# Biases of three row-wise products written into PSUM by ScalarE instead of multiplied in by TensorE

## The chip, the cores and the metric

One core of a Trainium2 chip. The metric is the device time of one execution in microseconds (us). Times are compared with the kernel before on the same chip; lower is better.

## The reference

Four layers of a graph network over 100000 nodes of 64 features and 50000 edges sorted by target. Each layer normalizes its input row by row, clips it at zero, and adds a result to x:

```python
h = relu(layernorm(x)); x = x + two_hops(h)                  # gather and segment sums
h = relu(layernorm(x)); x = x + (normalized_sum(h @ W) + b)  # layer 1
h = relu(layernorm(x)); x = x + (relu((h + agg) @ W1.T + b1) @ W2.T + b2)          # layer 2
h = relu(layernorm(x)); x = x + mlp([h, aggregated messages])  # layer 3, update: relu(. @ uW1 + ub1) @ uW2 + ub2
```

A node that is no edge's target gets its layers 1 to 3 from its own row alone, with no gather. The kernel works this out for all nodes (the "dense" work) and later overwrites the rows of the nodes with edges. The biases in question are b (layer 1), b2 (layer 2) and ub2 (layer 3).

## The kernel before, in words

**Stages.** The kernel is one program with an instruction stream for each engine, synchronized by counting semaphores. It sorts and indexes edges, runs two hops, then the dense stage, then a last stage for the nodes with edges. Only the dense stage holds work that the change alters, apart from three small loads at the start.

**Tiling of the dense work.** A tile is 128 partitions by G = 14 rows of 64 features (W = 896 fp32 values in each partition). There are 56 tiles in two lanes, q = 0 and 1, so 28 steps. Each lane has one PSUM tile, mm[q], of 1024 fp32 values in each partition: two banks of 512. Through it pass, one after the other, all of a tile's layers: the rows are turned (transposed) into mm, copied to SBUF by ScalarE, multiplied back into mm, and so on. Layer 1 (h1) is turn, copy, product with wg, sum "x2". Layer 2 (h2) is turn, copy, wide product with w2a, relu with its bias in ScalarE (line 1427), product with w2b, sum "x3". Layer 3 (h3) is turn, copy, two wide products (even and odd rows) with a relu each, product with u2, sum "out". The sums are VectorE's (L1942, L1945, L1950); they read mm together with a tile in SBUF.

**The three row-wise products** go through the helper `by_row` (line 1032). For each bank it first issues a matmul that writes the bias into PSUM (line 1040: rows3, a 128x128 bf16 matrix, times the bias row split into three bf16 parts, up to 512 columns), then 7 products (layers 1 and 2) or 14 (layer 3) that add onto it (line 1042). Layer 3 uses the two banks apart, 448 columns in each. An fp32 product is two records in the trace, so x14 means 7 products. The same helper serves the gathered ("source") tiles on the PSUM tile tp and the last stage; these are not changed.

**Order of work.** All 28 steps are software-pipelined in passes written out by hand (`one_pass`, once for each engine): a pass holds the second half of step l (h2 of lane 0, h3 of both lanes) and the first half of the next step j (h1 of both lanes, h2 of lane 1). Each engine runs its list in order. Passes come in three kinds: 14 with gathers by GpSimd of node rows for layer 1 (k = 0), 2 with none, 12 with gathers for layer 2 and a source product (k = 1). GpSimd issues 14 gathers for each of two tiles in a pass. In the first kind a gather waits for the store of the previous tile's rows (h, line 685, after `source_normal`, L2003, in VectorE's list).

**ScalarE's list** in a pass is squares (L1403, L1325), square roots (L1411, L1330), copies (L1419) and relus (L1427), 28 of its own for the dense work. In it the relu of the odd rows of lane 1 stands ahead of the square roots of layer 1, lane 0, and of layer 3, lane 0.

The semaphores are counted by keys (`Ticks`): `copied`, `hidden` (relus), `product`, `second` (last products of layers 2 and 3), `taken` (sums). A product of `dense_first` waits for `copied`, one of `dense_back` for `hidden`.

Of the kernel before, what the change touches and what calls it, by code (L numbers as in the profile page):

```python
# [5 lines left out]
P = 128  # L6
N = 100000
E = 50000
D = 64
# [5 lines left out]
G = 14  # L15
# [5 lines left out]
W = G * D  # L21
HB = G // 2
# [14 lines left out]
ALU = mybir.AluOpType  # L37
# [116 lines left out]
def gnn(nc, x, src, dst, edge_attr, edge_weight, W1g, b1g, W2a, b2a, W2b, b2b, mW1, mb1, mW2, mb2, uW1, ub1,  # L154
        uW2, ub2, out):
    ctx = ExitStack()
    with ctx:
# [42 lines left out]

        bias = sb("bias", [P, 4, 512], BF16)
        bcol = sb("bcol", [P, 3])
        BG, B2, BM, BU = range(4)
# [169 lines left out]
        s_fixpart = sem("first_node_sums_ready")  # L373
        WEIGHTS = 12 + 4 + 4 * 3 + 4

# [48 lines left out]
        class Dense:  # L424
# [14 lines left out]
                           [("h2", 0), ("h3", 1), ("h3", 0)])  # L439
            copied = Ticks(sem("dense_copied"), [("h2", 0), ("h3", 1), ("h3", 0), ("h1", 1), ("h1", 0), ("h2", 1)],  # L440
                           [("h2", 0), ("h3", 1), ("h3", 0)])
            product = Ticks(sem("dense_product"), [("h2", 0), ("even", 1), ("odd", 1), ("even", 0), ("h1", 1), ("odd", 0),
                                                   ("h1", 0), ("h2", 1)],
                            [("h2", 0), ("even", 1), ("odd", 1), ("even", 0), ("odd", 0)])
            hidden = Ticks(sem("dense_hidden"), [("h2", 0), ("even", 1), ("odd", 1), ("even", 0), ("odd", 0), ("h2", 1)],
                           [("h2", 0), ("even", 1), ("odd", 1), ("even", 0), ("odd", 0)])
            second = Ticks(sem("dense_second"), [("h2", 0), ("h3", 1), ("h3", 0), ("h2", 1)],
# [106 lines left out]
        def _(sp):  # L554
# [30 lines left out]
            for j, v in enumerate((b1g, b2b, mb2, ub2)):  # L585
                for p in range(3):
                    sp.dma_start(bias_f[p:p + 1, j, :].rearrange("p (r d) -> p r d", d=D),
                                 v.rearrange("(p r d) -> p r d", p=1, r=1).broadcast_to([1, 512 // D, D])).then_inc(s_weights, 16)
            with nc.allow_non_contiguous_dma(reason="bias columns"):
                for o, v in ((bcol[lo, 0:1], b2a), (bcol[hi, 0:1], b2a), (bcol[:, 1:2], mb1), (bcol[:, 2:3], ub1)):  # L590
                    sp.dma_start(o, v.rearrange("(d p) -> d p", p=1)).then_inc(s_weights, 16)
# [419 lines left out]
        def _(pe):  # L1011
            def turn(o, blocks, signal, key):
# [4 lines left out]
                signal.raise_by(t, key)  # L1017

            def product(o, weights, src_, b, extra=None, signal=None, key=None):

# [11 lines left out]
            def by_row(o, sources, weights, k, signal, key):  # L1032
# [11 lines left out]
                signal.raise_by(t, key)  # L1044


            pe.wait_ge(s_asked, 1)
# [105 lines left out]
            def dense_turn(j, n, q):  # L1153
                if j is None:
                    dn.turned.skip(pe, (n, q), idle_pass[0])
                    return
                pe.wait_ge(*dn.rows.at(j, (n, q)))
                if n == "h1" and not (isinstance(j, int) and j == 0):
                    pe.wait_ge(*dn.taken.at(j - 1, ("out", q)))
                turn(mm[q], [flat(lane_h[q])[:, c * P:c * P + P] for c in range(HB)], dn.turned, (n, q))  # L1160

            def dense_first(j, q):
                if j is None:
                    dn.product.skip(pe, ("h1", q), idle_pass[0])
                    return
                pe.wait_ge(*dn.copied.at(j, ("h1", q)))
                by_row(mm[q], [flat(lane_v[q])], wg[:, :], BG, dn.product, ("h1", q))

# [11 lines left out]
            def dense_back(j, n, q):  # L1180
# [3 lines left out]
                if n == "h2":  # L1184
                    pe.wait_ge(*dn.hidden.at(j, ("h2", q)))
                    by_row(mm[q], [flat(lane_z[q])], w2b[:, :], B2, dn.second, (n, q))
                else:
                    pe.wait_ge(*dn.hidden.at(j, ("odd", q)))
                    by_row(mm[q], [flat(lane_z[q]), flat(lane_v[q])], u2[:, :], BU, dn.second, (n, q))

# [130 lines left out]
        def _(act):  # L1321
# [99 lines left out]
            def dense_relu(j, n, q):  # L1421
# [5 lines left out]
                dn.hidden.raise_by(nc.scalar.activation(flat(o), mm[q][:, 0:W], ACT.Relu, bias=bcol[:, k:k + 1]), (n, q))  # L1427

            def source_copy(i, b):
                f = sp_[1]  # L1430
# [3 lines left out]
            def one_pass(k, i, first, j, l, between=None):  # L1434
# [10 lines left out]
                dense_std(j, "l1", 1)  # L1445
                dense_relu(l, "h2", 0)
                dense_square(j, "l1", 0)
                if k is not None:
# [4 lines left out]
                if k is not None:  # L1453
                    ln_stds(sp_[k], i, [0], "l")
                dense_relu(l, "odd", 1)
                dense_std(j, "l1", 0)
                if k is not None:
                    ln_squares(sp_[k], i, [1], "l")
                dense_std(l, "l3", 0)
                dense_copy(l, "h3", 0)  # L1460
                dense_copy(j, "h1", 1)
                if k is not None:
                    ln_stds(sp_[k], i, [1], "l")
                dense_relu(l, "even", 0)
                dense_relu(l, "odd", 0)
                dense_square(j, "l2", 1)
                dense_std(j, "l2", 1)
                dense_copy(j, "h1", 0)
                dense_copy(j, "h2", 1)
                dense_relu(j, "h2", 1)  # L1470

            passes(act, one_pass, None, 0)
# [59 lines left out]
        def _(dve):  # L1532
# [403 lines left out]
            def dense_add(j, n, q):  # L1936
# [9 lines left out]
                else:  # L1946
                    dve.wait_ge(*dn.second.at(j, ("h3", q)))
                    if not (isinstance(j, int) and j == 0):
                        dve.wait_ge(s_dense[q], 16 * j)
                    ins = V.tensor_tensor(lane_o[q].rearrange("p (g s) d -> p s g d", s=2),  # L1950
                                          lane_y[q].rearrange("p (g s) d -> p s g d", s=2),
                                          mm[q][:, :].rearrange("p (s c) -> p s c", s=2)[:, :, 0:HB * D]
                                          .rearrange("p s (g d) -> p s g d", d=D), ALU.add)
                dn.taken.raise_by(ins, (n, q))
# [323 lines left out]
```

## Time and profile before

| | us |
|---|---|
| median of 3 runs | 6347.57 |
| lowest, highest | 6327.03, 6363.79 |
| the profiled execution's own time | 6348.94 |
| its span, first to last instruction | 6347.2 |
| dense stage in it | from about 2320 to 4430 |

The profile has one row for each engine's instructions in order of time. PE is TensorE's matmul and PEld its weight load, DVE is VectorE, ACT ScalarE, POOL GpSimd, SP SyncE. L1040 is line 1040 of the kernel. In a group of rows, the numbers are count, busy time, mean ns of one, and then the idle time of the engine just before these instructions with what ended it. "remote" means that the semaphore was raised at a moment at which the trace has no instruction ending. Ends of matmuls are modelled, so a completion can be later than the row says; a waiting engine's own start tells when it really came.

### The profile page before, as it was taken

To read this page: it belongs to the slowest core of one execution; us is meant where nothing else is said; L and a number is where in the kernel's file an instruction comes from. 1 tells how busy PE (TensorE), PEld (TensorE's weight loads), DVE (VectorE), ACT (ScalarE), POOL (GpSimd) and SP (SyncE) were. 2 spreads that over 40 slices of the span, in tenths; PEclk is the share of its full clock that TensorE was granted. 3 is DMA by queue.
4 is the path that set the end of the run, shared out by engine and by line. 5 is a ranking of instruction groups with operands and counts; after the bars stand their busy time and mean duration, and the time that the engine had idled before them with its cause. 6 is when DMAs were issued, how large, how long until landed. Compare 5 with 4: busy or idle time off the path is not lost. (4 is left out here: it accounts for less than half of the span.)

```text
span 6347.2 us, 66298 instructions
## 1 busy us (share of the span) xinstructions
PE 3726.7 (59%) x17362; PEld 2937.7 (46%) x17474; DVE 3358.9 (53%) x7361; ACT 1782.8 (28%) x3984; POOL 3368.5 (53%) x2947
## 2 busy tenths in 40 slices
PE   3655544552999964545454666665265566656664
PEld 1433333332999953434333444444254455545553
DVE  4433333332555546657565677776565555655561
ACT  2444333331111112223222233332132332323231
POOL 2777777774888863334333245444534545444533
PEclk8666666665555557767777778787677877877786
DMA  4333333323444422212121232222311211221110
GB/s 142 64 64 64 64 64 72 70 51 77 70 70 69 69 34 70 73 65 86 64 75 63 74 106 101 99 106 88 123 49 56 84 49 52 66 74 50 55 51 16
DMA packets 327117, 450.60 MB, mean 71 GB/s; under 512 B 207127, under 2 KB 225021, under 8 KB 326460
## 3 DMA queue, kind: packets, MB, share of 16 engines
q1 hardware_dynamic: 150988, 361.56, 16.0%
q0 software_dynamic: 176000, 87.72, 10.6%
q14 instruction: 96, 0.79, 0.0%
q8 instruction: 33, 0.54, 0.0%
HBM read 271.23 MB, written 212.59 MB: 76 GB/s over the span
## 5 line engine op out<-in xcount | busy, mean ns | idle before, releaser
L851 POOL DMA_INDIRECT ga<-table,isl x784 | 813.5, 1038 | 271.8 <-issue 246.8
L884 POOL DMA_INDIRECT hop<-acc,osl x392 | 643.8, 1642 | 262.6 <-DMA hop<-acc,osl 135.1
L920 POOL DMA_INDIRECT xu<-acc,osl x392 | 617.7, 1576 | 141.7 <-issue 101.9
L1085 PE MATMUL tp<-us,wide 128*128 128x64 f32 x1568 | 341.7, 422 | 528.0 <-DVE us L1712 449.1
L1085 PEld LDWEIGHTS tp<-us,wide 128*128 128x128 f32 x1568 | 336.6, 332 | 545.6 <-DVE us L1712 434.5
L983 POOL DMA_INDIRECT out_x<-acc,osl x392 | 416.2, 1062 | 133.8 <-issue 116.6
L1133 PE MATMUL tp<-us,wide 128*128 128x64 f32 x1568 | 416.8, 422 | 118.0 <-DVE wide L1871 117.2
L1016 PE MATMUL mm<-ident,wide 128*128 128x128 f32 x1176 | 218.9, 349 | 439.9 <-DVE wide L1950 193.1
L1100 PE MATMUL tp<-xw,cc 128*128 128x394 f32 x784 | 406.0, 615 | 115.2 <-ACT found L1364 79.8
L851 POOL DMA_INDIRECT ga<-xu,isl x392 | 393.2, 1003 | 139.0 <-issue 128.7
L851 POOL DMA_INDIRECT ga<-in_x,isl x392 | 398.3, 1016 | 119.8 <-issue 87.8
L1133 PEld LDWEIGHTS tp<-us,wide 128*128 128x128 f32 x1568 | 380.1, 332 | 122.6 <-issue 96.7
L1146 PE MATMUL tp<-acc,wide 128*128 128x64 f32 x1560 | 423.5, 427 | 0.8
L1689 DVE TENSOR_REDUCE st<-ga 128x14 f32<-128x896 f32 x28 | 30.4, 1086 | 738.1 <-DMA ga<-in_x,isl 738.1
L1016 PEld LDWEIGHTS mm<-ident,wide 128*128 128x128 f32 x1176 | 183.8, 184 | 455.5 <-issue 344.8
L1146 PEld LDWEIGHTS tp<-acc,wide 128*128 128x128 f32 x1560 | 372.1, 329 | 20.6 <-ACT acc L1392 5.5
L847 POOL COPY isl<-ptr_i 128x14 int32 (+1 forms) x56 | 47.0, 840 | 627.8 <-DVE us L1959 445.5
L1325 ACT ACTIVATE sq<-xc 128x896 f32<-128x896 f32 x196 | 184.6, 948 | 640.0 <-DVE xc L1692 573.1
L1419 ACT COPY cc<-mm 128x896 f32<-128x896 f32 x168 | 151.0, 906 | 739.1 <-remote 439.2
L1336 ACT COPY vt<-tp 128x896 f32<-128x896 f32 x196 | 176.7, 906 | 553.8 <-PE tp L1016 392.1
L1023 PE MATMUL mm<-cc,u1s 128*128 128x512 f32 x448 | 240.0, 667 | 152.5 <-ACT cc L1419 73.8
L1100 PEld LDWEIGHTS tp<-xw,cc 128*128 128x128 f32 x784 | 141.1, 219 | 365.4 <-ACT found L1364 274.2
(320 smaller groups left out, 8911.4 us busy)
## 6 DMA issues: line engine op xcount, KB each, us to landing
zx<-key_rows SPq DMA_DIRECT2D x56, 896.0 KB, 8.2
wide<-xu SPq DMA_DIRECT2D x84, 448.0 KB
out_x<-wide SPq DMA_DIRECT2D x56, 448.0 KB
table<-acc SPq DMA_DIRECT2D x56, 448.0 KB, 2.4
xin<-xs SPq DMA_DIRECT2D x56, 448.0 KB
wide<-table SPq DMA_DIRECT2D x56, 448.0 KB
xu<-in_x SPq DMA_DIRECT2D x25, 1000.0 KB
hop<-zeros SPq DMA_DIRECT2D x1, 12544.0 KB
```

Source lines behind the costliest of these rows:

```text
L851: nc.gpsimd.indirect_dma_start(o[:, g, :], None, table, bass.IndirectOffsetOnAxis(idx[:, g:g + 1], 0)).then_inc(s, 16)
L884: nc.gpsimd.indirect_dma_start(hop, bass.IndirectOffsetOnAxis(osl[b][:, g:g + 1], 0), acc[b][:, g, :], None, bounds_check=hop_max, oob_is_ ...
L920: nc.gpsimd.indirect_dma_start(xu, bass.IndirectOffsetOnAxis(osl[b][:, g:g + 1], 0), acc[b][:, g, :], None, bounds_check=all_max, oob_is_e ...
L983: nc.gpsimd.indirect_dma_start(out, bass.IndirectOffsetOnAxis(osl[b][:, g:g + 1], 0), acc[b][:, g, :], None, bounds_check=nodes_max, oob_i ...
L1016: t = nc.tensor.transpose(o[0:w, j * P:j * P + P], blk, ident[:, :])
L1023: t = nc.tensor.matmul(o[:, c:c + n], weights, flat(src_)[:, c:c + n], start=True, stop=extra is None)
L1085: t = nc.tensor.matmul(o[:, g * D:g * D + D], equal[b][:, c, (g % 2) * P:(g % 2) * P + P], us[b][:, c, :], start=n == 0, stop=n == 1)
L1100: f.key_row.raise_by(nc.tensor.matmul(tp[1][:, at:at + KEYS], reach[:, g * P:g * P + P], key_steps, start=True, stop=True), ("g", b, g))
L1133: t = nc.tensor.matmul(o, equal_run[:, 2 * q + n, mine:mine + P], us[b][:, 2 * q + n, :], start=n == 0, stop=alone and n == 1)
L1146: t = nc.tensor.matmul(o, equal_run[:, c, 2 * P + mine:3 * P + mine], passed[:, c, :], start=False, stop=n == 1)
L1325: f.squared.raise_by(nc.scalar.activation(full(lane_s[q]), full(lane_c[q]), ACT.Square), (n, q))
L1336: f.copied.raise_by(nc.scalar.copy(flat(vt[b]), tp[b][:, 0:W]), (n, b))
```

## The change

Three bias rows are kept in SBUF in fp32, on all partitions (`bias_row`, three more loads at the start). After the copy of h1, the relu of h2 and the relu of the odd rows, ScalarE waits for its own instruction, then copies the bias, repeated 14 times, over the 896 columns of mm (`dense_seed`). The product then waits for that copy and adds all its blocks onto it (`onto`), with no bias matmul; layer 3 uses 896 columns without a gap. Turned blocks of h1 set the start flag only on the first block in each bank (`turn_once`), so that later matmuls add to all its columns. There are six seeds in a pass.

```diff
+        bias_row = sb("bias_row", [P, 3, D])
...
-        WEIGHTS = 12 + 4 + 4 * 3 + 4
+        WEIGHTS = 12 + 4 + 4 * 3 + 3 + 4
...
+            for j, v in enumerate((b2b, ub2, b1g)):
+                sp.dma_start(bias_row[:, j, :], v.rearrange("(p d) -> p d", p=1).broadcast_to([P, D])).then_inc(s_weights, 16)
...
+            def turn_once(o, blocks, signal, key):
+                for j, blk in enumerate(blocks):
+                    t = nc.tensor.matmul(o[:, j * P:j * P + P], blk, ident[:, :], start=j % 4 == 0, stop=True,
+                                         is_transpose=True, skip_group_check=True)
+                signal.raise_by(t, key)
...
+            def onto(o, sources, weights, signal, key):
+                w = weights.shape[1]
+                for n_src, src_ in enumerate(sources):
+                    for j in range(HB):
+                        at = (n_src * HB + j) * w
+                        t = nc.tensor.matmul(o[:, at:at + w], src_[:, j * P:j * P + P], weights, start=False, stop=True,
+                                             skip_group_check=True)
+                signal.raise_by(t, key)
...
-                turn(mm[q], [flat(lane_h[q])[:, c * P:c * P + P] for c in range(HB)], dn.turned, (n, q))
+                blocks = [flat(lane_h[q])[:, c * P:c * P + P] for c in range(HB)]
+                (turn_once if n == "h1" else turn)(mm[q], blocks, dn.turned, (n, q))
...
-                pe.wait_ge(*dn.copied.at(j, ("h1", q)))
-                by_row(mm[q], [flat(lane_v[q])], wg[:, :], BG, dn.product, ("h1", q))
+                pe.wait_ge(*dn.copied.at(j, ("h1 bias", q)))
+                onto(mm[q], [flat(lane_v[q])], wg[:, :], dn.product, ("h1", q))
...
-                    pe.wait_ge(*dn.hidden.at(j, ("h2", q)))
-                    by_row(mm[q], [flat(lane_z[q])], w2b[:, :], B2, dn.second, (n, q))
+                    pe.wait_ge(*dn.hidden.at(j, ("h2 bias", q)))
+                    onto(mm[q], [flat(lane_z[q])], w2b[:, :], dn.second, (n, q))
...
-                    by_row(mm[q], [flat(lane_z[q]), flat(lane_v[q])], u2[:, :], BU, dn.second, (n, q))
+                    pe.wait_ge(*dn.hidden.at(j, ("odd bias", q)))
+                    onto(mm[q], [flat(lane_z[q]), flat(lane_v[q])], u2[:, :], dn.second, (n, q))
...
+            def dense_seed(j, n, q):
+                key, signal = (n + " bias", q), dn.copied if n == "h1" else dn.hidden
...
+                act.wait_ge(*signal.at(j, (n, q)))
+                row = bias_row[:, ("h2", "odd", "h1").index(n), :].unsqueeze(1).broadcast_to([P, G, D])
+                signal.raise_by(nc.scalar.copy(mm[q][:, 0:W].rearrange("p (g d) -> p g d", d=D), row), key)
...
                 dense_relu(l, "odd", 1)
+                dense_seed(l, "odd", 1)
                 dense_std(j, "l1", 0)
...
                 dense_copy(j, "h1", 0)
+                dense_seed(j, "h1", 0)
                 dense_copy(j, "h2", 1)
                 dense_relu(j, "h2", 1)
+                dense_seed(j, "h2", 1)
...
-                                          mm[q][:, :].rearrange("p (s c) -> p s c", s=2)[:, :, 0:HB * D]
-                                          .rearrange("p s (g d) -> p s g d", d=D), ALU.add)
+                                          mm[q][:, 0:W].rearrange("p (s g d) -> p s g d", s=2, d=D), ALU.add)
```

The other three seeds stand in the same way right behind the relu of h2, lane 0, the copy of h1, lane 1, and the relu of the odd rows, lane 0.

## Rows read from the trace of the kernel before

**Rows 1.** The page's head and its first part: busy time and share of each engine.

```profile
span 6347.2 us, 66298 instructions
...
PE 3726.7 (59%) x17362; PEld 2937.7 (46%) x17474; DVE 3358.9 (53%) x7361; ACT 1782.8 (28%) x3984; POOL 3368.5 (53%) x2947
```

**Rows 2.** Engines, granted clock and DMA by stretch: the two halves of the dense stage.

```profile
2320.00:3430.00 1110.00, 548.32 (x2706) 416.04 (x2737) 693.79 (x1092) 301.25 (x406) 400.45 (x421) 0.74 0.21 70
3560.00:4430.00 870.00, 534.55 (x2711) 406.77 (x2745) 618.31 (x936) 255.92 (x348) 384.05 (x358) 0.78 0.28 99
```

**Rows 3.** Groups by line, whole span: VectorE's three additions that read a biased product.

```profile
L1942 DVE TENSOR_TENSOR wide<-wide,mm 128x896 f32<-128x896 f32 x56 | 60.7, 1083 | 106.4 <-PE mm L1042 60.8 <-remote 45.6
...
L1945 DVE TENSOR_TENSOR wide<-wide,mm 128x896 f32<-128x896 f32 x56 | 60.8, 1085 | 161.9 <-remote 90.4 <-PE mm L1042 71.5
L1950 DVE TENSOR_TENSOR wide<-wide,mm 128x896 f32<-128x896 f32 x56 | 60.7, 1084 | 232.1 <-remote 223.1 <-PE mm L1042 8.8
```

**Rows 4.** Groups by line: ScalarE's copy out of PSUM, and its copy within SBUF.

```profile
L1419 ACT COPY cc<-mm 128x896 f32<-128x896 f32 x168 | 151.0, 906 | 739.1 <-remote 439.2 <-PE mm L1016 295.7 <-issue 4.2
...
L1513 ACT COPY acc<-zx 128x896 f32<-128x896 f32 x28 | 24.8, 934 | 0.0
```

**Rows 5.** Timeline, pass of the first half: one product with bias, granted clock below it.

```profile
2828.71 1.01 ACT L1427 ACTIVATE zx<-mm,bcol 128x896 f32<-128x896 f32 x1 [5.74 <-PE mm L1023]
...
2829.77 0.10 PEld L1040 LDWEIGHTS mm<-bias,rows 128*128 128x128 bf16 x1 [1.80 <-ACT zx L1427]
...
2830.01 1.05 PE L1042 MATMUL mm<-w2b,zx 128*128 128x128 f32 x8
...
2831.06 0.83 PE L1042 MATMUL mm<-w2b,zx 128*128 128x128 f32 x6
...
2831.93 1.09 DVE L1945 TENSOR_TENSOR wide<-wide,mm 128x896 f32<-128x896 f32 x1 [0.55 <-PE mm L1042]
...
2829.00:2832.00 3.00, 2.11 (x16) 1.89 (x16) 2.45 (x4) 2.27 (x3) 0.00 (x0) 1.00 0.29 112
```

**Rows 6.** The same for the product of the other lane, later in the pass.

```profile
2844.39 0.61 PE L1040 MATMUL mm<-bias,rows 128*128 128x512 bf16 x1 [1.10 <-ACT zx L1427]
...
2844.80 1.92 PE L1042 MATMUL mm<-w2b,zx 128*128 128x128 f32 x8
...
2846.50 0.53 PE L1040 MATMUL mm<-bias,rows 128*128 128x384 bf16 x1
...
2846.82 1.49 PE L1042 MATMUL mm<-w2b,zx 128*128 128x128 f32 x6
...
2848.35 1.09 DVE L1945 TENSOR_TENSOR wide<-wide,mm 128x896 f32<-128x896 f32 x1 [4.04 <-PE mm L1042]
...
2844.00:2848.00 4.00, 3.60 (x16) 3.46 (x17) 0.31 (x1) 2.02 (x3) 0.00 (x0) 0.50 0.00 0
```

**Rows 7.** Timeline, late in the same pass, then busy time of the engines there.

```profile
2868.17 1.01 ACT L1427 ACTIVATE cc<-mm,bcol 128x896 f32<-128x896 f32 x1 [3.14 <-PE mm L1023]
...
2871.13 1.67 PE L1042 MATMUL mm<-u,cc 128*128 128x64 f32 x14
...
2893.17 1.09 DVE L1950 TENSOR_TENSOR wide<-wide,mm 128x896 f32<-128x896 f32 x1 [18.23 <-remote]
...
2866.00:2904.00 38.00, 8.22 (x48) 6.66 (x46) 13.70 (x30) 3.20 (x5) 25.97 (x27) 0.63 0.27 84
```

**Rows 8.** Timeline, a pass of the second half.

```profile
3733.49 1.09 DVE L1945 TENSOR_TENSOR wide<-wide,mm 128x896 f32<-128x896 f32 x1 [4.99 <-remote]
...
3747.46 0.34 DVE L1923 RECIPROCAL st<-st 128x14 f32<-128x14 f32 x2 [2.47 <-ACT st L1411]
...
3755.27 1.09 DVE L1950 TENSOR_TENSOR wide<-wide,mm 128x896 f32<-128x896 f32 x1 [5.44 <-remote]
```

**Rows 9.** Timeline of the start: SyncE's last weight, VectorE's first use.

```profile
51.27 0.43 SPq L591 DMA_DIRECT2D bcol<-in_L_gnn_ub  x1
...
66.05 1.23 DVE L1665 CAST cc<-cc 128x2048 bf16<-128x2048 f32 x1
```

More of the change, by code:

```diff
@@ L439, in gnn @@
                            [("h2", 0), ("h3", 1), ("h3", 0)])
-            copied = Ticks(sem("dense_copied"), [("h2", 0), ("h3", 1), ("h3", 0), ("h1", 1), ("h1", 0), ("h2", 1)],
+            copied = Ticks(sem("dense_copied"), [("h2", 0), ("h3", 1), ("h3", 0), ("h1", 1), ("h1 bias", 1), ("h1", 0),
+                                                 ("h1 bias", 0), ("h2", 1)],
                            [("h2", 0), ("h3", 1), ("h3", 0)])
@@ L444, in gnn @@
                             [("h2", 0), ("even", 1), ("odd", 1), ("even", 0), ("odd", 0)])
-            hidden = Ticks(sem("dense_hidden"), [("h2", 0), ("even", 1), ("odd", 1), ("even", 0), ("odd", 0), ("h2", 1)],
-                           [("h2", 0), ("even", 1), ("odd", 1), ("even", 0), ("odd", 0)])
+            hidden = Ticks(sem("dense_hidden"), [("h2", 0), ("h2 bias", 0), ("even", 1), ("odd", 1), ("odd bias", 1),
+                                                 ("even", 0), ("odd", 0), ("odd bias", 0), ("h2", 1), ("h2 bias", 1)],
+                           [("h2", 0), ("h2 bias", 0), ("even", 1), ("odd", 1), ("odd bias", 1), ("even", 0), ("odd", 0),
+                            ("odd bias", 0)])
             second = Ticks(sem("dense_second"), [("h2", 0), ("h3", 1), ("h3", 0), ("h2", 1)],
@@ L1184, in dense_back @@
                 if n == "h2":
-                    pe.wait_ge(*dn.hidden.at(j, ("h2", q)))
-                    by_row(mm[q], [flat(lane_z[q])], w2b[:, :], B2, dn.second, (n, q))
-                else:
-                    pe.wait_ge(*dn.hidden.at(j, ("odd", q)))
-                    by_row(mm[q], [flat(lane_z[q]), flat(lane_v[q])], u2[:, :], BU, dn.second, (n, q))
+                    pe.wait_ge(*dn.hidden.at(j, ("h2 bias", q)))
+                    onto(mm[q], [flat(lane_z[q])], w2b[:, :], dn.second, (n, q))
+                else:
+                    pe.wait_ge(*dn.hidden.at(j, ("odd bias", q)))
+                    onto(mm[q], [flat(lane_z[q]), flat(lane_v[q])], u2[:, :], dn.second, (n, q))
             def source_turn(i, b, first):
@@ L1427, in dense_relu @@
                 dn.hidden.raise_by(nc.scalar.activation(flat(o), mm[q][:, 0:W], ACT.Relu, bias=bcol[:, k:k + 1]), (n, q))
+            def dense_seed(j, n, q):
+                key, signal = (n + " bias", q), dn.copied if n == "h1" else dn.hidden
+                if j is None:
+                    signal.skip(act, key, idle_pass[0])
+                    return
+                act.wait_ge(*signal.at(j, (n, q)))
+                row = bias_row[:, ("h2", "odd", "h1").index(n), :].unsqueeze(1).broadcast_to([P, G, D])
+                signal.raise_by(nc.scalar.copy(mm[q][:, 0:W].rearrange("p (g d) -> p g d", d=D), row), key)
             def source_copy(i, b):
@@ L1446, in one_pass @@
                 dense_relu(l, "h2", 0)
+                dense_seed(l, "h2", 0)
                 dense_square(j, "l1", 0)
@@ L1461, in one_pass @@
                 dense_copy(j, "h1", 1)
+                dense_seed(j, "h1", 1)
                 if k is not None:
@@ L1465, in one_pass @@
                 dense_relu(l, "odd", 0)
+                dense_seed(l, "odd", 0)
                 dense_square(j, "l2", 1)
```

## The prediction

> **What bounds the kernel now.** I read the page's first part first: no engine is busy for more than 59% of the span, and ScalarE, which gets the new work, for only 28% [rows 1]. So nothing is decided by busy time; what counts is whose wait ends last. Then I read the busy time by stretch. In the two long halves of the dense stage VectorE is the busiest engine (693.79 of 1110 us, 618.31 of 870), TensorE is busy about half the time or a little more, ScalarE under a third, and the mean granted clock is 0.74 and 0.78 of 2.4 GHz, so TensorE often works at the lower of its two levels, 0.50 or 1.2 GHz [rows 2]. The loop alternates between VectorE at work and VectorE waiting for a chain through TensorE and ScalarE. Where such a chain ends in a biased product, VectorE's next instruction is one of three additions. In the groups by line the idle time ahead of these is 106.4, 161.9 and 232.1 us, 500 us in all; of it 45.6, 90.4 and 223.1 us ended "remote" [rows 3]. For these 500 us the change counts directly. Elsewhere VectorE comes to the addition with the product already there.
>
> **What one product costs now, and after.** The change takes away two bias matmuls per product, six products per pass, 28 passes, that is 336 matmuls with their weight loads, and adds 168 ScalarE copies of 128x896 from SBUF into PSUM. No row shows that copy. The nearest are a copy out of PSUM, 906 ns, and a copy within SBUF, 934 ns [rows 4]; I take 0.93 us, as both ends agree. Between it and the next instruction lies a hand-off: the relu at 2828.71 ends at 2829.72, and TensorE's weight load begins at 2829.77, 0.05 us later [rows 5]. The product waits for the seed and not for the relu now, so each product starts 0.98 us later. ScalarE's wait for its own instruction ahead of the seed I put at up to another 0.05 us, and take none.
>
> Saved at clock 1.00: the first bias matmul stands between 2829.77 and 2830.01, 0.24 us [rows 5]. At clock 0.50 the two take 2844.80 - 2844.39 = 0.41 us and 2846.82 - 2846.50 = 0.32 us, together 0.73 [rows 6]; the second at full clock is taken as half of that, 0.16, so together 0.40. So **a product on the path is later by 0.98 - 0.40 = 0.58 us at the high clock, by 0.98 - 0.73 = 0.25 us at the low one.** All six on the path in every pass would be 168 x 0.58 = +97 us; all seeds hidden and every saved matmul on the path would be -168 x 0.40 = -67 us. These are the outer bounds of the plain sum.
>
> **Late completions.** A third case matters. The last product of a pass shown starts when the odd rows' relu ends, 2869.18, and its last group of matmuls is recorded to begin at 2871.13 and to take 1.67 us. But VectorE's addition, idle since 18.23 us earlier, starts only at 2893.17, released by "remote" [rows 7]. That is 24.0 us for 30 matmuls (28 and 2 bias ones), 0.8 us each, against 2.2 us for 16 in the undisturbed product [rows 5]. In that stretch GpSimd gathers (25.97 of 38 us busy) and DMA moves 84 GB/s [rows 7]. I don't know what holds TensorE there. If it is paid per instruction, two matmuls less are -1.6 us, and with the seed the product comes 1.6 - 0.98 = 0.6 us earlier. If it lasts until the gathers end, the change is 0. If it isn't per instruction and ends early, it is +0.58. I take -0.6 for this one product, because 0.8 us per matmul is the plainest reading, and 0 for the other late one, in the second half (3733.49, remote after 4.99 us [rows 8]), whose stall is shorter.
>
> **The sum.** I went through one pass of each kind and kept the products for which VectorE stands waiting.
> - 14 passes of the first half: x3 of lane 1 at high clock (VectorE idle 0.55 us ahead of it [rows 5]) +0.58; x3 of lane 0 at low clock (idle 4.04 us [rows 6]) +0.25; x2 of lane 0, of the same kind, +0.25; out of lane 0 [rows 7] -0.6. Together +0.5, x14 = +7 us. The lane-1 products of x2 and out are there about a microsecond before VectorE is; that cover hides their seeds. If it is gone, each costs the 0.25 to 0.58 above, at most 2 x 14 x 0.58 = +16 us.
> - 2 passes between, without gathers and so without stalls: the same four, the last +0.58 twice (both lanes), 0.58 + 0.25 + 0.25 + 1.16 = 2.2, x2 = +4 us.
> - 12 passes of the second half: x3 of lane 0 0; out of lane 1 (idle 5.44 us [rows 8]) between +0.25 and +0.58, so +0.4. Together +0.4, x12 = +5 us. The other four have VectorE's own work as cover, of 0.1 to 1.4 us; gone, at most 4 x 12 x 0.58 = +28 us.
> - Start flags of the turned blocks: the instructions stay the same in number and shape, 0. Layer 3's addition reads 896 columns without a gap, same size, 0 (it takes 1084 ns now, as the two others do [rows 3]).
> - Three more loads on SyncE at the start: one issue takes 0.43 us [rows 9], so 1.3 us of SyncE; VectorE's first use of a loaded row comes at 66.05, 14 us after the issues' end at 51.7 [rows 9], and this hides it: 0, at most +2. GpSimd's queue and the other DMA queues get nothing new.
>
> Together +16, rounded for the own wait of the seed to **+18 us**. The profiled execution took 6348.94 us (span 6347.2 [rows 1]), 0.02% over the median of 6347.57, so both give the same: 6348.94 + 18 = **6367 us**, +0.3%. About 0.5%, 32 us, is what a measurement of this kernel can tell from no change, so my forecast is "same".
>
> **The rivals.**
> *1. Faster: the stalls are paid per instruction throughout.* Then the removed matmuls relieve more than one product. If the remote idle time of the additions shrinks as the matmuls do, by 2 of 30 for out (223.1 x 0.067 = 15 us) and by 2 of 16 for the others (136.0 x 0.125 = 17 us) [rows 3], and the seeds are hidden, it is -32 us. If the two late products of each first-half pass each save 2 x 0.8 us, it is 14 x 3.2 = -45 us. Between them about -40: **6309 us**. For it: those 359 us of remote idle. Against: the seed also stands in these chains, and a stall tied to the gathers' end gives nothing back. Chance 0.26.
>
> *2. Slower: the seed in ScalarE's list delays VectorE's reciprocals.* The seed after the odd relu of lane 1 stands ahead of two square roots. In a second-half pass VectorE waits 2.47 us for such a square root already, at 3747.46, released by ScalarE [rows 8]. Every wait behind that seed grows by 0.98 us. In the pass shown VectorE then stands idle 5.44 us for out of lane 1 [rows 8], so the delay is swallowed; it decides as soon as that later wait is under about 1 us, or when the reciprocals lead to lane 0's next turn, which waits for the rows made from them. With two such delays in a pass, 2 x 0.98 x 28 = +55 us on top of the +18: **6421 us**, +1.1%. Chance 0.22.
>
> *3. Slower: TensorE's clock falls.* TensorE now idles 0.98 us longer ahead of each product. At 1.00 a product takes 2831.93 - 2829.77 = 2.2 us [rows 5], at 0.50 it takes 2848.35 - 2844.39 = 4.0 us [rows 6]. The slow one came after an idle 1.10 us, the fast one after 1.80 us [rows 5, 6], so such a gap alone doesn't bring the clock down; that speaks against it. If one or two products of a pass fell from one level to the other, 1.5 x 1.8 x 28 = +76, with the +18: **6443 us**. Chance 0.10. A rule speaks for this rival: the Trainium skill, "Perfetto Trace Analysis", section Matmul Optimizations, says that the matmul engine "dynamically scales power based on utilization, so it's important that matmuls execute back-to-back in batches". By that rule this change, which puts a ScalarE copy between two batches, would go the way of rival 3, and by the gaps just read it would not.
>
> *That the change doesn't do what it says* (a start flag that drops the seed, say) would leave the same instructions and waits, and so the same time; it needs no chance of its own.
>
> **How the numbers follow.** The forecast has 0.42. Its own range is from +0 (late products give back more) to +44 us (covers gone: 16 + 28), nearly all within 0.5%. From the four cases, as faster / same / slower: forecast 0.05 / 0.32 / 0.05, rival 1 0.21 / 0.05 / 0, rival 2 0 / 0.05 / 0.17, rival 3 0 / 0.01 / 0.09. In sum **faster 0.26, same 0.43, slower 0.31**. The range goes from rival 1's far end with a little of the noise, -54 us, 6295, to nearly rival 3's time, **6440**; what is left out is the low end of rival 1 and half of rival 3.
>
> **What would show it.** In the profile after: 168 ScalarE copies into mm of 0.9 to 1.0 us (ScalarE's busy time +156 us), TensorE's rows of line 1040 fewer by 336, and each first-half x3 product starting about 1 us after its relu's end. The forecast is right if the idle time ahead of the x2 and x3 additions grows by about 0.2 to 0.6 us per pass and that ahead of out hardly changes. Rival 1 shows as out's and x3's remote idle time falling by over 30 us; rival 2 as the waits of the reciprocals for the square roots growing without the additions' waits shrinking; rival 3 as a mean granted clock well under 0.74 and 0.78 in the two halves. The prediction is wrong from the ground if the late completions don't depend on TensorE's matmuls at all but move with GpSimd's gathers: then a pass's length is set by when they start.

## The result and the profile after

The changed kernel takes 6404.76 us (median of 16 runs, 6352.17 to 6438.74) against 6339.32 us before (16 runs beside it): a ratio of **1.0101, 95% interval 1.0075 to 1.0128**, +64 us (48 to 81). The time lies in the range that was given, the ratio lies outside the half per cent of the likeliest case. The profiled execution of after took 6377.28 us, in the lower part of its runs, so the rows below show less of the loss than the medians do.

First the head and busy times, which answer to [rows 1]:

```profile
span 6375.5 us, 66239 instructions
...
PE 3829.4 (60%) x17082; PEld 3026.1 (47%) x17138; DVE 3365.4 (53%) x7361; ACT 1933.0 (30%) x4152; POOL 3367.6 (53%) x2947
```

TensorE has 336 fewer weight loads and 280 fewer matmul records (the trace before holds only 280 records of the 336 bias matmuls), and ScalarE has 168 more instructions and 150 us more to do. No engine is near its limit, as before. But TensorE, with less to do, is busy for 103 us longer. Most of this lies in the two halves of the dense stage; the columns are those of [rows 2], the granted clock third from the end:

```profile
2320.00:3430.00 1110.00, 611.90 (x2517) 463.35 (x2517) 681.04 (x1063) 368.84 (x483) 394.45 (x418) 0.66 0.20 69
3560.00:4430.00 870.00, 549.65 (x2627) 431.39 (x2638) 620.93 (x918) 324.41 (x423) 390.55 (x360) 0.74 0.29 100
```

The clock fell from 0.74 to 0.66 and from 0.78 to 0.74. In the first half TensorE was busy 612 us with 2517 records, where 2706 took 548 us before. Next, two lines of before: the variance sum that waits for a square and the reciprocal that waits for a square root:

```profile
L1917 DVE TENSOR_REDUCE st<-cc 128x14 f32<-128x896 f32 x112 | 120.2, 1074 | 4.2 <-ACT cc L1403 4.2
...
L1923 DVE RECIPROCAL st<-st 128x14 f32<-128x14 f32 x168 | 35.7, 226 | 58.3 <-issue 32.6 <-ACT st L1411 25.3 <-ACTq L102 0.2
```

and the groups by line after that answer to [rows 3], with the seed (L1461), the variance sum (L1957) and the reciprocal (L1963):

```profile
L1461 ACT COPY mm<-bias_row 128x896 f32<-128x896 f32 x168 | 152.8, 909 | 5.3
...
L1957 DVE TENSOR_REDUCE st<-cc 128x14 f32<-128x896 f32 x112 | 120.3, 1075 | 32.7 <-ACT cc L1427 28.4 <-issue 4.2
...
L1990 DVE TENSOR_TENSOR wide<-wide,mm 128x896 f32<-128x896 f32 x56 | 60.9, 1087 | 139.7 <-PE mm L1066 85.8 <-remote 40.9 <-issue 13.0
L1985 DVE TENSOR_TENSOR wide<-wide,mm 128x896 f32<-128x896 f32 x56 | 60.8, 1086 | 142.8 <-PE mm L1066 84.7 <-remote 55.0 <-issue 3.0
L1982 DVE TENSOR_TENSOR wide<-wide,mm 128x896 f32<-128x896 f32 x56 | 60.8, 1085 | 224.8 <-remote 156.8 <-PE mm L1036 31.6 <-PE mm L1066 20.7
...
L1963 DVE RECIPROCAL st<-st 128x14 f32<-128x14 f32 x168 | 35.8, 226 | 62.2 <-ACT st L1435 32.0 <-issue 29.6 <-ACTq L102 0.2
```

The three additions (x2 L1982, x3 L1985, out L1990) wait 507.3 us, before 500.4. The sum hides a trade. What ended "remote" went from 359.1 to 252.7 us, a saving of 106 us, and moved: most of it now stands ahead of x2, no longer ahead of out. What TensorE's own recorded end released went from 141.1 to 222.8 us. The variance sum, which waited 4.2 us for ScalarE before, waits 32.7 us, 28.4 of it for ScalarE. The reciprocals' wait hardly grew, from 58.3 to 62.2 us. A late pass of the kind in [rows 7] shows where the stall sits now:

```profile
2802.24 1.01 ACT L1451 ACTIVATE cc<-mm,bcol 128x896 f32<-128x896 f32 x1 [12.02 <-remote]
...
2803.28 0.91 ACT L1461 COPY mm<-bias_row 128x896 f32<-128x896 f32 x1
...
2804.12 0.94 ACT L1427 ACTIVATE cc<-cc 128x896 f32<-128x896 f32 x1
...
2804.24 3.25 PE L1066 MATMUL mm<-u,zx 128*128 128x64 f32 x14 [11.85 <-ACT cc L1451]
2805.10 1.09 DVE L1957 TENSOR_REDUCE st<-cc 128x14 f32<-128x896 f32 x1 [4.16 <-issue]
...
2807.18 3.11 PEld L1066 LDWEIGHTS mm<-u,cc 128*128 128x128 f32 x14
2807.28 3.19 PE L1066 MATMUL mm<-u,cc 128*128 128x64 f32 x14
...
2810.51 1.09 DVE L1990 TENSOR_TENSOR wide<-wide,mm 128x896 f32<-128x896 f32 x1 [4.33 <-PE mm L1066]
```

ScalarE waits 12.02 us, remote, for the wide product of the odd rows, where before it was VectorE that waited for the last one. Behind the relu stands the seed, and behind the seed the square that VectorE's variance sum waits for (4.16 us). Then the last product, at the low clock and unstalled, takes until 2810.51. So all three of the prediction's rival mechanisms can be seen here at once: a late completion, ScalarE's order, and the clock. The experiments weigh them.

### The profile page after: what moved, and what is told of

The parts are those of the page before. It is cut to its first block and busy times, and to the rows that moved or that the text cites. A ratio compares the mean times of both kernels' runs of the same rounds, so it can differ in the third digit from the quotient of the medians.

```text
span 6375.5 us, 66239 instructions
## 1 busy us (share of the span) xinstructions
PE 3829.4 (60%) x17082; PEld 3026.1 (47%) x17138; DVE 3365.4 (53%) x7361; ACT 1933.0 (30%) x4152; POOL 3367.6 (53%) x2947
## 5 line engine op out<-in xcount | busy, mean ns | idle before, releaser
L1416 ACT ACTIVATE acc<-tp,h 128x64 f32<-128x64 f32 x392 | 101.7, 310 | 721.1 <-PE tp L1169 553.2
L1770 DVE SCALAR_TENSOR_TENSOR cc<-cc,cont,us 128x64 f32<-128x64 f32 x391 | 111.3, 285 | 339.1 <-ACT us L1528 174.8
```

Of the source, the lines that this page charges most:

```text
L1770: ins = V.scalar_tensor_tensor(o(g), prev, factor[:, bass.ds(col + g, 1)], msg(g), ALU.mult, ALU.add)
```

## The experiments

Each ratio is against the kernel before on the same chip. Four kernels ran together each time. The median of the kernel before was 6362 us beside the first four, 6224 beside the next, 6396 beside the last, so times of different groups are not compared directly; clocks and pass times of the dense stage are. Those come from one profiled execution of each kernel.

### First group: the parts with all gathers

**No bias at all.** From the kernel before:

```diff
-                by_row(mm[q], [flat(lane_v[q])], wg[:, :], BG, dn.product, ("h1", q))
+                no_bias(mm[q], [flat(lane_v[q])], wg[:, :], dn.product, ("h1", q))
```

The same for w2b and u2; `no_bias` is `by_row` without line 1040, its first product in each bank with the start flag.

> The kernel before, with the 336 bias matmuls of the three dense products left out and no seed in their place (the first product of each bank sets the start flag; the three biases are missing from the dense rows). Theory W (what counts is the latency of the chain that VectorE waits for): each of four waited products a pass loses 0.40 to 0.73 us, 28 x 4 x 0.55 = -60 us, ratio about 0.990. Theory C (the chip grants TensorE less clock when it has less to do between waits): the mean granted clock of the first half, 0.74 before and 0.66 in the changed kernel, falls to under 0.70 here too, and the ratio is 0.997 to 1.005. Theory O (the seeds delay others in ScalarE's list): no seeds, so no loss; ratio as W says.

Measured: 0.9939 (0.9906 to 0.9971), about -39 us, with a granted clock of 0.71 and 0.74 in the two halves. The clock fell, but not to under 0.70 as theory C has it, and the time fell too, two thirds of what W forecast.

**Seeds and bias matmuls.** From the changed kernel, `onto` replaced by `by_row` with the same waits, and layer 3's addition reading two banks:

```diff
-                    onto(mm[q], [flat(lane_z[q])], w2b[:, :], dn.second, (n, q))
+                    by_row(mm[q], [flat(lane_z[q])], w2b[:, :], B2, dn.second, (n, q))
```

> The changed kernel with all its seeds and waits, but the products begin with their bias matmuls again, which overwrite the seed (layer 3 in two banks as before). Only the seeds' cost is left. Theory W: four waited products a pass x 0.98 us x 28 = +110 us, ratio 1.017. Theory O: +110 and the reciprocals' delay, up to +165, ratio 1.026, and the same waits for square roots as in the changed kernel. Theory C: the clock of the first half is back near 0.74, since the 336 matmuls are there, and the ratio is under 1.010, below the changed kernel's.

Measured: 1.0118 (1.0064 to 1.0172), +75 us, clock 0.69 and 0.77. That is not below the changed kernel's ratio, against C in its strict form, and below W's +110, which lies at the upper edge of the interval. With the first run it adds up within the intervals: -0.6% for the matmuls, +1.2% for the seeds, +1.0% measured for both. The longer wait for a seed alone, with every bias matmul still there, took the clock of the first half from 0.74 to 0.69.

**The seed behind the square roots.**

```diff
                 dense_relu(l, "odd", 1)
-                dense_seed(l, "odd", 1)
                 dense_std(j, "l1", 0)
                 if k is not None:
                     ln_squares(sp_[k], i, [1], "l")
                 dense_std(l, "l3", 0)
+                dense_seed(l, "odd", 1)
```

> The changed kernel with one seed moved in ScalarE's list: that of layer 3, lane 1, stands behind the two square roots (and the source tile's square between them) instead of ahead of them. Theory O: VectorE's waits for those square roots (1.36 and 0.75 us in the passes with gathers) are gone, and with them up to 28 x 0.98 = 27 us of the +65; ratio to the kernel before about 1.006. Theories W and C: the lane 1 product starts up to 1.5 us later, in a chain that has slack; ratio stays 1.010 or grows to 1.012.

Measured: 1.0153 (1.0089 to 1.0218). It is no better and perhaps worse. The groups by line:

```profile
L1990 DVE TENSOR_TENSOR wide<-wide,mm 128x896 f32<-128x896 f32 x56 | 60.9, 1087 | 203.5 <-PE mm L1066 158.7 <-remote 32.5 <-issue 12.3
...
L1963 DVE RECIPROCAL st<-st 128x14 f32<-128x14 f32 x168 | 35.7, 226 | 33.4 <-ACT st L1435 26.9 <-issue 5.9 <-ACTq L102 0.2
```

The reciprocals' idle time is 33.4 us, where it was 62.2 in the changed kernel; but in a second trace of the unaltered changed kernel, shown below, it is 38.1 us, so the gain that theory O forecast is not clear of the spread between executions. What the move cost is clear: ahead of out the idle time is 203.5 us, against 139.7 and 161.3 in the two traces of the changed kernel. Added up by lane from the timelines, all of it lies at lane 1, whose seed was moved: 117 us against 43 and 34.

**Filler.** Extra matmuls on a PSUM tile that is unused in these passes, ahead of each of the six waits for a seed:

```diff
+            def filler():
+                for c in range(4 if fill[0] else 0):
+                    nc.tensor.matmul(tp[0][:, 0:P], ident[:, :], ident[:, :], start=True, stop=True)
...
+                    filler()
                     pe.wait_ge(*dn.hidden.at(j, ("odd bias", q)))
```

> The changed kernel with four extra 128x128x128 fp32 matmuls (into a PSUM tile that no one reads) ahead of each of the six waits for a seed, in the 13 looped passes of the first half: TensorE has about 0.9 us (at the high clock) to 1.8 us (at the low one) more to do while ScalarE does a relu or copy and a seed, 312 matmuls in all. Theory C: the mean granted clock of the first half rises from 0.66 to 0.74 or more, and that half gets shorter by some 20 us; ratio 1.005 to 1.007. Theory W: the wait is longer than the filler, so nothing changes, 1.010, or it is a little longer where the filler ends last, 1.013. Theory O: 1.010.

Measured: 1.0039 (1.0005 to 1.0074), with more work in it than the changed kernel has. The busy times of the first half, the columns as above:

```profile
2320.00:3430.00 1110.00, 623.48 (x3105) 500.85 (x3105) 676.95 (x1060) 368.57 (x482) 395.53 (x422) 0.72 0.22 69
```

The clock there is 0.72 instead of 0.66. Ahead of x3 of lane 0 VectorE waits 2.7 to 3.2 us in all 13 passes with filler; in the changed kernel it waits 4.2 us or more in 8 of them. One such product, with the filler ahead of it:

```profile
2770.48 1.54 PE L1064 MATMUL tp<-ident 128*128 128x128 f32 x8
2772.72 1.83 PE L1072 MATMUL mm<-w2b,zx 128*128 128x128 f32 x14 [0.71 <-ACT mm L1471]
```

This product accounts for 14 us of the half; the ratios differ by 0.6%, about 39 us. The rest is not traced: the passes of the first half take 77.8 us in this profiled execution, in those of the changed kernel 77.8 and 78.7.

### Second group: control of the filler, and the stage with few gathers

**The changed kernel again**, as it is:

> The changed kernel itself, unaltered, on the chip of the next three: the measure for the filler. All theories: 1.010, between 1.007 and 1.013, granted clock of the first half about 0.66.

Measured: 1.0101 (1.0061 to 1.0140), clock 0.66 in the first half: the same as on the first chip. The two lines for out and the reciprocals, for the comparison above:

```profile
L1990 DVE TENSOR_TENSOR wide<-wide,mm 128x896 f32<-128x896 f32 x56 | 60.9, 1087 | 161.3 <-PE mm L1066 94.1 <-remote 55.2 <-issue 11.9
...
L1963 DVE RECIPROCAL st<-st 128x14 f32<-128x14 f32 x168 | 35.8, 227 | 38.1 <-ACT st L1435 21.2 <-issue 16.2 <-ACTq L102 0.2
```

**Filler of one column**: `tp[0][:, 0:1]` and `ident[:, 0:1]` in the filler, all else as there.

> The filler run with the same 312 extra matmuls in the same places, but one column each instead of 128, so that TensorE has the same number of instructions and hardly any work for its columns. Theory C (the work keeps the clock up): the clock falls back to about 0.66 and the ratio to that of the changed kernel, 1.010. Theory P (the extra instructions only shift TensorE's work against the gathers): as in the filler run, 1.004, with or without the clock. If weight loads alone keep the clock up: clock near 0.72 and 1.004.

Measured: 1.0156 (1.0114 to 1.0198).

```profile
2320.00:3430.00 1110.00, 655.72 (x2997) 538.63 (x2997) 654.32 (x1020) 355.09 (x465) 385.70 (x417) 0.66 0.21 66
```

The clock is 0.66, as without any filler, and the time is no better than the changed kernel's on the same chip. The same product as above, in this run:

```profile
2769.84 1.71 PE L1064 MATMUL tp<-ident 128*128 128x1 f32 x8
2772.09 3.35 PE L1072 MATMUL mm<-w2b,zx 128*128 128x128 f32 x14 [0.54 <-ACT mm L1471]
```

This filler occupies TensorE about as long (1.71 us against 1.54) and leaves as short a gap ahead of the product (0.54 us against 0.71), yet the product takes 3.35 us and not 1.83. So the full filler's gain comes neither from having more instructions nor from moving TensorE's work against the gathers. Of the two fillers, only the one with which the clock rose brought a gain.

**Few gathers, before and after.** In both kernels one gather of the 14 is left, and the waits count one:

```diff
-                        gather(ga[b], table, isl[b], f.got[b])
+                        gather(ga[b], table, isl[b], f.got[b], range(1))
...
-                own.wait((f.got[b], 16 * G * (i + 1)), (f.load[b], 32 * (i + 1)))
+                own.wait((f.got[b], 16 * (i + 1)), (f.load[b], 32 * (i + 1)))
```

> The kernel before with one of the 14 gathers of each tile in the dense stage (the other 13 columns keep old values, so the aggregated sums of layers 1 and 2 are wrong). It is the base for the next run: the late completions of TensorE should be gone (360 to 630 us of them recorded in the dense stage before), and passes take about 58 to 62 us instead of 72 to 82. 28 x 13 = -370 us, ratio about 0.942.

> The changed kernel with one of the 14 gathers of each tile, as the run before this. Against that run, theory W: every pass is like the two between the halves, +2.2 us each, x28 = +62 us, so the ratio to the kernel before is 0.010 above the other's. Theory L (in the changed kernel the removed matmuls give back time in the late completions): without them the loss is larger than the 65 us measured, +100 us or more, 0.016 above. Theory C: the clock of the dense stage falls by 0.05 or more between the two runs; if it does not, the clock's fall needs the gathers.

Measured: 0.9301 (0.9271 to 0.9332) and 0.9492 (0.9454 to 0.9530), medians 5788.76 and 5904.36 us. **With few gathers the change costs 116 us, not 64.** Both kernels are faster than forecast (0.942 for the first), and the ratios lie 0.019 apart, more than W's 0.010 and L's 0.016. The additions of the kernel before with few gathers (x3, x2, out):

```profile
L1945 DVE TENSOR_TENSOR wide<-wide,mm 128x896 f32<-128x896 f32 x56 | 60.7, 1084 | 46.5 <-PE mm L1042 46.5
...
L1942 DVE TENSOR_TENSOR wide<-wide,mm 128x896 f32<-128x896 f32 x56 | 60.6, 1082 | 28.5 <-PE mm L1042 28.5
L1950 DVE TENSOR_TENSOR wide<-wide,mm 128x896 f32<-128x896 f32 x56 | 60.5, 1080 | 7.8 <-PE mm L1042 7.8
```

and of the changed one (out, x3, x2):

```profile
L1990 DVE TENSOR_TENSOR wide<-wide,mm 128x896 f32<-128x896 f32 x56 | 60.8, 1086 | 72.1 <-PE mm L1066 72.1
L1985 DVE TENSOR_TENSOR wide<-wide,mm 128x896 f32<-128x896 f32 x56 | 60.8, 1086 | 76.1 <-PE mm L1066 76.1
...
L1982 DVE TENSOR_TENSOR wide<-wide,mm 128x896 f32<-128x896 f32 x56 | 60.6, 1082 | 32.2 <-PE mm L1066 32.2
```

No wait of the additions ends "remote" any more: the late completions are gone with the gathers. The additions wait 82.8 us before and 180.4 us after, and this difference of 97.6 us is most of the cost. The stage is so regular now that one product can be read in full. Before, x3 of lane 0, the product of [rows 6] (the expectation of the few-gathers run without bias, below, calls it lane 1; in VectorE's list it is lane 0):

```profile
2743.22 1.01 ACT L1427 ACTIVATE zx<-mm,bcol 128x896 f32<-128x896 f32 x1 [2.87 <-PE mm L1023]
...
2744.28 0.39 PE L1040 MATMUL mm<-bias,rows 128*128 128x512 bf16 x1 [1.10 <-ACT zx L1427]
...
2744.50 1.05 PE L1042 MATMUL mm<-w2b,zx 128*128 128x128 f32 x8
...
2745.56 0.83 PE L1042 MATMUL mm<-w2b,zx 128*128 128x128 f32 x6
...
2746.43 1.09 DVE L1945 TENSOR_TENSOR wide<-wide,mm 128x896 f32<-128x896 f32 x1 [2.22 <-PE mm L1042]
```

After, in one pass:

```profile
2720.88 1.01 ACT L1451 ACTIVATE zx<-mm,bcol 128x896 f32<-128x896 f32 x1 [2.87 <-PE mm L1036]
2721.92 0.91 ACT L1461 COPY mm<-bias_row 128x896 f32<-128x896 f32 x1
...
2722.88 3.35 PE L1066 MATMUL mm<-w2b,zx 128*128 128x128 f32 x14 [2.04 <-ACT mm L1461]
...
2726.27 1.09 DVE L1985 TENSOR_TENSOR wide<-wide,mm 128x896 f32<-128x896 f32 x1 [4.41 <-PE mm L1066]
```

and in the next pass of the same run:

```profile
2780.56 1.01 ACT L1451 ACTIVATE zx<-mm,bcol 128x896 f32<-128x896 f32 x1 [2.87 <-PE mm L1036]
2781.60 0.91 ACT L1461 COPY mm<-bias_row 128x896 f32<-128x896 f32 x1
...
2782.56 1.83 PE L1066 MATMUL mm<-w2b,zx 128*128 128x128 f32 x14 [2.04 <-ACT mm L1461]
...
2784.43 1.09 DVE L1985 TENSOR_TENSOR wide<-wide,mm 128x896 f32<-128x896 f32 x1 [2.88 <-PE mm L1066]
```

The idle time in brackets tells it. TensorE now stands 2.04 us ahead of the product where it stood 1.10: the seed costs 0.94 us. In the second fence the product runs at the high clock in 1.83 us, and VectorE waits 2.88 us instead of 2.22, **+0.66**. In the first the same 14 records take 3.35 us, and VectorE waits 4.41 us: **another 1.53 us that the clock takes.** The busy times of the first half, with few gathers, before:

```profile
2400.00:3100.00 700.00, 446.63 (x2439) 331.38 (x2437) 611.36 (x971) 267.96 (x361) 28.14 (x48) 0.87 0.23 84
```

and after:

```profile
2400.00:3100.00 700.00, 471.45 (x2111) 352.97 (x2110) 568.35 (x906) 310.64 (x405) 29.91 (x48) 0.74 0.21 77
```

The clock is 0.87 before and 0.74 after. Of 13 passes of the first half, 8 have a wait of 4.2 us or more ahead of this product after the change; before it, 2 have one over 3 us. In the second half (3150 to 3800) the clock is 0.88 and 0.79. A pass, from one x2 addition of a lane to the next, takes 54.13 us before and 58.37 us after (mean of the first 13 intervals), in the second half 58.08 and 61.19 us (mean of the last 11).

### Third group: which part of it is the clock

**Few gathers with filler**: the changed kernel with few gathers and the full filler.

> The changed kernel with few gathers, with the filler of four 128-column matmuls ahead of each wait for a seed in the 13 looped passes of the first half. Base: the changed kernel with few gathers, 0.9492, passes of 58.4 us and clock 0.74 in the first half (kernel before with few gathers: 0.9301, 54.1 us, 0.87). Theory C (a good part of the 4.2 us per pass is the lower clock): clock back to 0.85 or more, passes of about 56 us, 13 x 2.2 = -29 us, ratio 0.945. Theory W (only the seed's latency): 0.949 or longer, passes of 58.4 us or more at whatever clock.

Measured: 5895.00 us. Since the kernel before took 6396 us on this chip and 6224 us on the other, the ratio says nothing here, and I read the passes. One product in the timeline, the filler (tp<-ident) at the top:

```profile
2701.72 1.92 PE L1064 MATMUL tp<-ident 128*128 128x128 f32 x8
...
2701.97 1.01 ACT L1461 ACTIVATE zx<-mm,bcol 128x896 f32<-128x896 f32 x1 [2.87 <-PE mm L1036]
2703.01 0.91 ACT L1471 COPY mm<-bias_row 128x896 f32<-128x896 f32 x1
...
2703.97 1.83 PE L1072 MATMUL mm<-w2b,zx 128*128 128x128 f32 x14 [0.33 <-ACT mm L1471]
...
2705.84 1.09 DVE L1995 TENSOR_TENSOR wide<-wide,mm 128x896 f32<-128x896 f32 x1 [2.88 <-PE mm L1072]
```

and the busy times of the first half:

```profile
2400.00:3100.00 700.00, 499.96 (x2817) 398.07 (x2817) 601.99 (x956) 329.49 (x429) 30.00 (x50) 0.85 0.22 82
```

The clock is 0.85, the product runs in 1.83 us, and x3 of lane 0 waits 2.88 to 3.00 us in each of these passes; 4.4 us no longer occur. A pass takes 55.44 us. Of the 4.24 us per pass that the change costs in this half, 2.93 come back, 38 us in 13 passes. The second half, which has no filler, stays at passes of 58.8 and 60.6 us in turn, as without it. This run is on another chip than its two bases; outside the dense stage its span is 35 us longer than that of the changed kernel with few gathers, and that the stage itself is the same on both chips is assumed here and in the next two runs.

**Few gathers, no bias.** The first run's edit with few gathers.

> The kernel before with few gathers and with the 336 bias matmuls left out, no seeds (aggregated sums and biases are wrong). VectorE there waits for one product a pass only, x3 of lane 1, 2.2 us. Theory W: that wait shrinks by 0.40 us at the high clock, 28 x 0.4 = -11 us, ratio 0.928. Theory C: the clock of the first half falls from 0.87 towards 0.80 or less, the wait grows by up to 1.8 us in some passes, and the ratio is 0.930 to 0.935. It also says whether the -0.6% of the same edit with all gathers is saved work in the chain (then -0.2% here) or relief of the late completions (then none here).

Measured: 5832.98 us. From the first x2 addition to the 55th the stage takes 1501.4 us, in the kernel before with few gathers 1500.1: **leaving out the 336 matmuls saved nothing that one execution of each can show**. x3 of lane 0 waits 1.94 us in seven passes, 0.28 less than 2.22, and 3.41 to 3.48 us in six of the 13, and the clock shows it:

```profile
2400.00:3100.00 700.00, 448.14 (x2280) 333.07 (x2279) 608.87 (x973) 268.16 (x362) 28.83 (x49) 0.81 0.22 83
```

0.81 instead of 0.87. What the high-clock passes gain the others lose.

**Few gathers, seeds and bias.** The second run's edit with few gathers.

> The seeds and their waits with few gathers, the products beginning with their bias matmuls all the same. Theory W: the changed kernel with few gathers plus 0.40 us for each of three waited products, 28 x 3 x 0.4 = +34 us, ratio 0.955. Theory C: the 336 matmuls keep the clock of the first half above 0.80 and pay for themselves, 0.949 or less.

Measured: 5945.16 us. The stage takes 1616.3 us against 1607.7 of the changed kernel with few gathers, passes of 58.28 us against 58.37 in the first half, clock 0.80 against 0.74. In that half the kept matmuls cost nothing, as C says, though it expected a clock above 0.80; over the stage they cost 9 us, less than W's 34. The clock is not back at 0.87, so the longer wait lowers it by itself, even with the matmuls there.

**The kernel before with filler**, two matmuls per wait, all gathers:

> The kernel before, all gathers, with two extra 128x128x128 fp32 matmuls into an unused PSUM tile ahead of each wait of a biased product in the 13 looped passes of the first half (0.45 us at the high clock, where the wait for the relu or copy lasts 1.1 to 1.8 us). Theory C: the clock of the first half rises from 0.74 to 0.80 and the ratio is 0.995 to 0.998, a version faster than both. Theory W: 1.000; if the filler lengthens the late completions by 0.8 us per matmul, 24 x 0.8 x 0.25 x 13 = +60 us, 1.010.

Measured: 0.9959 (0.9939 to 0.9979), 6364.23 against 6395.82 us: faster than both kernels. But its first half has a clock of 0.75, not 0.80:

```profile
2320.00:3430.00 1110.00, 621.92 (x3086) 494.71 (x3130) 709.52 (x1110) 306.21 (x418) 413.78 (x432) 0.75 0.22 71
```

The gain is measured. In all 13 passes with filler x3 of lane 0 waits 2.1 to 3.0 us, where in the kernel before it waits over 4 us in nine; this product's part is 15 us of the 32 between the medians. That the clock brings the rest is not shown, and what does stays open.

## Why the prediction was right, and where it was not

- **The bound** was read rightly. VectorE's waits for the products are where the change acts; with few gathers they make up 98 us of 108 (the stage's 1500.1 to 1607.7). The cover that was to hide the seeds holds there for x2; for out it does not: each lane waits about 1.1 us more per pass of the first half, where it waited 0.
- **The seed's price** was right: 0.93 + 0.05 us forecast, 0.909 us for the copy and 0.94 us later at TensorE measured. The Trainium skill, "ScalarE: Activation LUTs", section "ACT is a hardware spline evaluator", has ScalarE faster into PSUM than into SBUF; the trace agrees by a little, 909 ns against the 934 of [rows 4].
- **The net at a fixed clock** was right: +0.58 forecast at the high clock, +0.66 measured. The saved matmuls are worth 0.28 us there and not 0.40. At the low clock, with all gathers, x3 of lane 0 waits 4.41 us where it waited 4.03: +0.38, +0.25 forecast.
- **The step that failed is the sum's clock.** Each product was costed at the clock that it had before. The change itself took the clock down, in both halves, with all gathers (0.74 to 0.66, 0.78 to 0.74) and with few (0.87 to 0.74 in the first, 0.88 to 0.79 in the second), and a product that falls to the low level costs 1.53 us more. In the first half with few gathers 2.93 of 4.24 us per pass came back with the filler; the other 53 of the stage's 108 us, between the halves and in the second, no run divides between seed and clock. This was rival 3, with a chance of 0.10, and the argument against it was weak: it compared two single gaps of 1.10 and 1.80 us with the clock of the product just behind them. With few gathers the same gap of 2.04 us stands ahead of a product at the low clock in one pass and at the high clock in the next, so single gaps could not decide it. The rule of the Trainium skill, "Perfetto Trace Analysis", section Matmul Optimizations, on batches back to back spoke for the rival, and the trace agrees with it: with the seed between the batches the clock fell from 0.87 to 0.74. The Trainium skill, "TensorE: Matmul & The Clock Gate", Part 1, by which activity releases the throttle, agrees too: in the changed kernel with few gathers the clock went from 0.74 to 0.85 when the waits were filled.
- **Late completions** were mis-sized. The forecast gave them -0.6 us for one product a pass, -8 us. The removed matmuls alone give -39 us with all gathers and nothing with few, so a relief of the size that rival 1 had (-40) is real; and the change's loss shrinks from 116 us to 64 when the gathers are there. That it is paid per instruction, as rival 1 has it, is not shown: the additions' remote idle time fell by 107 us without the bias matmuls, their whole idle time by 72, where 2 in 30 and 2 in 16 gave 32. It did not decide because the seeds and the clock cost more.
- **Rival 2** had the wrong wait. It forecast longer waits of the reciprocals for the square roots; their idle time went from 58.3 to 62.2 us and to 38.1 in the second trace of the changed kernel. What the seeds held up was the square: the variance sum waits 32.7 and 42.9 us, 28.4 and 25.8 of it for ScalarE, before 4.2. How much of this a later wait swallows is not shown, and moving one seed behind the square roots gave no gain, as the product behind that seed then cost more.
- **The form of the cases** was the deeper mistake. Three mechanisms stood as alternatives, each with its own time, and all three were at work together: about -39 for the matmuls with gathers, +116 for seed and clock with few. The sum of these, +77, is coarse, as the two come from different stages and chips; it is near the +64 (48 to 81) measured. The range held because its ends were set by the rivals, and partly by luck, as errors of opposite sign met in the time. The sign that the forecast named for itself failed: the idle time ahead of x2 grew by 4.2 us per pass and not by 0.2 to 0.6, that ahead of x3 shrank by 0.7, and that ahead of out shrank by 3.3. The likeliest change, +18, was 46 us too small, and "slower by over 0.5%" had 0.31 where "same" had 0.43.

What holds TensorE back while gathers run is not settled: the runs show that it goes with the gathers, not through what.

## What to carry to other kernels

Taking instructions from TensorE and giving them to another engine inside a chain can lengthen TensorE's wait (here from 1.10 to 2.04 us), and the rest of its work can become slower (here the clock went from 0.87 to 0.74); price such a change at both clock levels and ask first which one it will get. When several mechanisms in a profile do not exclude each other, add their terms before giving chances. To separate a steady cost from a noisy stage, remove the noise's source (here 13 of 14 gathers) in both kernels: a difference of 1% became readable pass by pass.

## What the hardware showed that was not expected

- 312 extra matmuls in the first half made the changed kernel's loss smaller, 1.0039 against 1.0101, and the same number with one column each did not, 1.0156; the granted clock was 0.72, 0.66 and 0.66.
- Removing 336 matmuls from chains that VectorE waits for moved the stage by 1.3 us in 1500 when the gathers were few.
- With 13 of 14 gathers gone, all waits that ended "remote" ahead of the additions were gone too, 359 us to 0, and the kernel was 7% faster, though GpSimd itself was busy for only 400 of 1110 us in the first half [rows 2].
